# Value products on all four quarters of the TensorE array, in a small decoder on one core

## The diff under test

Heads 0 to 7 of a job go to bank Op as before; heads 8 to 15 go to bank AC (the two are now one tensor OA), and there each batch's result is written to the other batch's partitions. In what follows, columns 64 to 127 of y hold the other batch. The copy after the transpose of y is made in two parts, of which the second exchanges the two halves of the tokens. For an A job the maximum of each half of the heads is taken, the two tokens' maxima are exchanged by a small matmul with the identity, and y is rounded in two parts with two scales. For a D job the value projection gives its last 8 columns (n of heads 8 to 15) with the batches exchanged. In `plan`, `values` takes both banks and several costs are changed.

```diff
-        add("values", n, "tensor", 1.92, [...], "Op", [("norm", n)])
+        add("values", n, "tensor", 1.1, [...], "OA", [("norm", n)])
         if A:
-            add("yq", n, "vector", 1.06, [("norm", n)])
+            add("ymax", n, "vector", 0.3, [("norm", n)])
+            add("swap", n, "tensor", 0.15, [("ymax", n)], "Mp", [("yq", n)])
+            add("yq", n, "vector", 0.95, [("swap", n)])
-        add("yTin", n, "scalar", 0.32, [("yT", n), before("out")])
+        add("yTin", n, "scalar", 0.6, [("yT", n), before("out")])
...
+        return {"FU": ("FU0", "FU1"), "OA": ("Op", "AC")}.get(st[s][3], (st[s][3],))
...
             def project_values(n):
-                mm(Mp[:, 0:D + H], xnT[:, n % DEEP, :], w_v["D"], start=True, stop=True).then_inc(S["projv_mm"], 1)
+                mm(Mp[:, 0:D + 8], xnT[:, n % DEEP, :], w_v["D"][:, 0:D + 8], start=True, stop=True)
+                for a in range(2):
+                    ins = mm(Mp[64 * a:64 * a + 64, D + 8:D + H], xnT[:, n % DEEP, 64 - 64 * a:128 - 64 * a], w_v["D"][:, D + 8:D + H],
+                             start=True, stop=True)
+                ins.then_inc(S["projv_mm"], 1)
...
             def values(n):
                 fill("Op", (S["normed"], n + 1))
+                fill("AC", (S["normed"], n + 1))
...
-                for h in range(H):
-                    for a in range(2):
-                        c = slice(64 * a, 64 * a + 64)
-                        v = {...}[L]
-                        ins = mm(Op[c, w * h:w * h + w], pT[c, b, h, :], v, start=True, stop=True)
+                for i in range(H // 2):
+                    for r in range(2):
+                        h = 8 * r + i
+                        for a in range(2):
+                            c = slice(64 * a, 64 * a + 64)
+                            o = slice(64 * (a ^ r), 64 * (a ^ r) + 64)
+                            v = {...}[L]
+                            ins = mm(OA[o, r, w * i:w * i + w], pT[c, b, h, :], v, start=True, stop=True)
...
+            def swap_max(n):
+                i, b = nth(n, "A"), n % DEEP
+                fill("Mp", (S["swap_in"], i + 1))
+                pe.wait_ge(S["ymax_ready"], i + 1)
+                for a in range(2):
+                    ins = mm(Mp[64 * a:64 * a + 64, 0:2], ident[:, 64 - 64 * a:128 - 64 * a], ymax[:, b, :], start=True, stop=True)
+                ins.then_inc(S["swap_mm"], 1)
...
             def y_turned(n):
-                if kind[n] == "A":
-                    nc.scalar.activation(yintT[:, b, :], AC[:, 0:P], ACT.Copy, bias=-MAGIC).then_inc(S["yT_in"], 1)
-                else:
-                    copy(yT[:, b, :], (AC if OUT_BANK[kind[n]] == "AC" else Op)[:, 0:P]).then_inc(S["yT_in"], 1)
+                nc.scalar.activation(o[0:64, :], src[0:64, 0:P], ACT.Copy, bias=bias)
+                nc.scalar.activation(o[64:128, :].rearrange("p (a n) -> p a n", a=2),
+                                     src[64:128, 0:P].rearrange("p (a n) -> p a n", a=2)[:, ::-1, :], ACT.Copy, bias=bias)\
+                    .then_inc(S["yT_in"], 1)
...
+            def largest_y(n):
+                i, b = nth(n, "A"), n % DEEP
+                dve.wait_ge(S["normed"], n + 1)
+                v.tensor_reduce(ymax[:, b, :], y[:, b, :, :].rearrange("p (r h) c -> p r (h c)", r=2), X, ALU.max,
+                                apply_absolute_value=True).then_inc(S["ymax_ready"], 1)
...
             def quantise_y(n):
-                quantise(y[:, b, :, :].rearrange("p h c -> p (h c)"), ygam[:, b, :], small[:, 1:2], yint[:, b, :])\
-                    .then_inc(S["quantised"], 1)
+                v.tensor_tensor(ybig[:, :], ymax[:, b, :], Mp[:, 0:2][:, ::-1], ALU.max).then_inc(S["swap_in"], 1)
+                dve.wait_ge(S["swap_in"], i + 1)
+                link(v.tensor_scalar(ygam[:, b, :], ybig[:, :], 1e-8, 1.0 / 127.0, ALU.max, ALU.mult))
+                link(v.reciprocal(ybig[:, :], ygam[:, b, :]))
+                src = y[:, b, :, :].rearrange("p h c -> p (h c)")
+                for r in range(2):
+                    c = slice(64 * r, 64 * r + 64)
+                    ins = v.tensor_scalar(yint[:, b, c], src[:, c], ybig[:, r:r + 1], MAGIC, ALU.mult, ALU.add)
+                ins.then_inc(S["quantised"], 1)
```

More of the change, by code:

```diff
@@ L132, in stages @@
             add("exps", n, "scalar", 1.07, [("again", n), before("values")])
-        add("values", n, "tensor", 1.92, [("exps" if masked else "shift", n), L == "D" and ("add", n), A and ("qkvout", n),
-                                          L == "B" and ("tvin", t // 2), before("yT")], "Op", [("norm", n)])
+        add("values", n, "tensor", 1.1, [("exps" if masked else "shift", n), L == "D" and ("add", n), A and ("qkvout", n),
+                                          L == "B" and ("tvin", t // 2), before("yT")], "OA", [("norm", n)])
         add("norm", n, "vector", 0.33 if L == "D" else 0.62, [("values", n), before("yT"), L == "D" and ("nexp", n)])
         if A:
-            add("yq", n, "vector", 1.06, [("norm", n)])
+            add("ymax", n, "vector", 0.3, [("norm", n)])
+            add("swap", n, "tensor", 0.15, [("ymax", n)], "Mp", [("yq", n)])
+            add("yq", n, "vector", 0.95, [("swap", n)])
         ob = OUT_BANK[L]
         add("yT", n, "tensor", 0.1, [("yq" if A else "norm", n), before("out")], ob, [("yTin", n)])
-        add("yTin", n, "scalar", 0.32, [("yT", n), before("out")])
+        add("yTin", n, "scalar", 0.6, [("yT", n), before("out")])
         add("out", n, "tensor", 0.1 if A else 0.22, [("yTin", n)], ob, [("update", n)])
@@ L263, in banks @@
     def banks(s):
-        return ("FU0", "FU1") if st[s][3] == "FU" else (st[s][3],)
+        return {"FU": ("FU0", "FU1"), "OA": ("Op", "AC")}.get(st[s][3], (st[s][3],))
     events = [(t, 1, ()) for t in free_at.values()]
@@ L394, in build @@
         yint = sb("yint", [P, DEEP, D])
-        ygam = sb("ygam", [P, DEEP, 1])
+        ygam = sb("ygam", [P, DEEP, 2])
+        ymax, ybig = sb("ymax", [P, DEEP, 2]), sb("ybig", [P, 2])
         yT = sb("yT", [P, DEEP, P])
@@ L453, in build @@
         Qp = ctx.enter_context(nc.psum_tensor("Qp", [P, 512], F32))
-        Op = ctx.enter_context(nc.psum_tensor("Op", [P, 512], F32))
+        OA = ctx.enter_context(nc.psum_tensor("OA", [P, 2, 512], F32))
+        Op, AC = OA[:, 0, :], OA[:, 1, :]
         Mp = ctx.enter_context(nc.psum_tensor("Mp", [P, 512], F32))
-        AC = ctx.enter_context(nc.psum_tensor("AC", [P, 512], F32))
         dma_x, dma_text, dma_const, dma_param_a, dma_param = (sem(n) for n in (
@@ L473, in build @@
             "var_ready rstd_ready xn_ready xT_mm xT_in proj_mm projv_mm turn_mm took scores_mm shifted maxT_mm q_shifted again_mm "
-            "exps_ready pv_mm normed quantised yT_mm yT_in out_mm x_updated biased qkv_in rms_ready rms_in rotated added n_in").split()}
+            "exps_ready pv_mm normed quantised yT_mm yT_in out_mm x_updated ymax_ready swap_mm swap_in biased qkv_in rms_ready rms_in rotated added n_in").split()}
         C = {n: sem("C_" + n) for n in "var_ready rstd_ready xn_ready xT_mm xT_in logits_mm lg_in hot_ready rank_mm rank_took slot_ready "
@@ L847, in values @@
                 w = HD if L == "D" else AUG
-                for h in range(H):
-                    for a in range(2):
-                        c = slice(64 * a, 64 * a + 64)
-                        v = {"A": vtok[c, nth(n, "A") % 4, h % NG, :], "B": textv[c, t, h, :], "D": vn[c, b, HD * h:HD * h + HD]}[L]
-                        ins = mm(Op[c, w * h:w * h + w], pT[c, b, h, :], v, start=True, stop=True)
+                for i in range(H // 2):
[4 more added lines that the diff above has]
+                            o = slice(64 * (a ^ r), 64 * (a ^ r) + 64)
+                            v = {"A": vtok[c, nth(n, "A") % 4, h % NG, :], "B": textv[c, t, h, :], "D": vn[c, b, HD * h:HD * h + HD]}[L]
+                            ins = mm(OA[o, r, w * i:w * i + w], pT[c, b, h, :], v, start=True, stop=True)
                 ins.then_inc(S["pv_mm"], 1)
@@ L959, in _ @@
             pieces = dict(xT=turn_x, proj=project, turn=turn, scores=scores, maxT=turn_max,
-                          again=scores_again, projv=project_values, tk=text_keys, tv=text_values, values=values, yT=turn_y, out=project_out,
+                          again=scores_again, projv=project_values, tk=text_keys, tv=text_values, values=values, swap=swap_max, yT=turn_y, out=project_out,
                           text=turn_text, tnT=turn_tnorm, pT=turn_quarter, logits=logits, xgT=turn_rows, rank=rank,
@@ L1063, in y_turned @@
                     act.wait_ge(S["out_mm"], n - DEEP + 1)
-                if kind[n] == "A":
-                    nc.scalar.activation(yintT[:, b, :], AC[:, 0:P], ACT.Copy, bias=-MAGIC).then_inc(S["yT_in"], 1)
-                else:
-                    copy(yT[:, b, :], (AC if OUT_BANK[kind[n]] == "AC" else Op)[:, 0:P]).then_inc(S["yT_in"], 1)
```

(29 more changed lines are left out.)

## The computation

```python
x = x + L0_attn(layernorm(x))          # job A: 8-bit rounding per token, causal, softmax
x = x + L0_xattn(ctx, ctx, layernorm(x), mask)   # job B: softmax over the context
x = x + L0_ffn(layernorm(x))           # experts, two per token
x = x + L1_attn(layernorm(x))          # job D: causal, no softmax, scaled by n per head
...
def bitlinear(x, w, eps=1e-8):         # last step of A: y @ Wp
    gamma = maximum(max(abs(x), axis=-1, keepdims=True), eps) / 127.0   # one scale per token
    x_int = round(clip(x / gamma, -128.0, 127.0))
    ...
attn = softmax(scores)
y = einsum('bhqk,bhkd->bhqd', attn, v)       # the value products
y = y.transpose(0, 2, 1, 3).reshape(bsz, seqlen, dim)
return bitlinear(y, Wp)
```

## Baseline

| | before |
|---|---|
| time, median of 3 | 416.6 us |
| profiled execution: its own time / its span | 415.23 / 413.3 us |
| mean granted TensorE clock | 0.86 |
| TensorE busy (matmul) | 320.9 us, 78%, 4632 instructions |
| VectorE busy | 245.1 us, 59%, 794 |
| ScalarE busy | 173.0 us, 42%, 492 |
| GpSimd busy | 157.7 us, 38%, 185 |
| chain of waits, largest share by line | TensorE value products (line 852), 11% |

### One profiled run, no edit

One profiled execution on the slowest core, in us unless ns is written; L12 is line 12 of the kernel. 1 busy time (PEld: TensorE's weight loads), 2 busy tenths in 40 slices (PEclk: granted clock), 3 DMA queues, 4 the chain that ended last, 5 costly groups with the idle time before them and its releaser, 6 DMA issues.

```text
span 413.3 us, 12144 instructions
## 1 busy us (share of the span) xinstructions
PE 320.9 (78%) x4632; PEld 258.3 (63%) x4632; DVE 245.1 (59%) x794; ACT 173.0 (42%) x492; POOL 157.7 (38%) x185
## 2 busy tenths in 40 slices
PE   0389999999999886978887769998873786966433
PEld 0122478776778475977777668997862576944233
DVE  4943557777877672459222246433659876567863
ACT  1145833333622131343444437764454477314320
POOL 5146314115611710328543386303638524101430
PEclk9999999988998686798999999999995585776565
DMA  8900000000000161086777775634511000000000
GB/s 303 399 31 0 2 4 4 3 3 4 3 3 3 40 238 40 8 267 218 220 253 249 200 226 193 233 96 147 155 68 44 7 14 2 15 2 2 0 13 13
DMA packets 19722, 38.48 MB, mean 93 GB/s; under 512 B 2129, under 2 KB 13009, under 8 KB 19538
## 3 DMA queue, kind: packets, MB, share of 16 engines
q1 hardware_dynamic: 17458, 34.62, 25.4%
q0 software_dynamic: 1024, 2.10, 1.7%
q10 hardware_dynamic: 1184, 0.99, 0.7%
HBM read 29.98 MB, written 7.73 MB: 91 GB/s over the span
## 4 chain that ended last, share of the span: by engine, by line
PE 56%; DVE 12%; DMA 11%; issue 10%; ACT 4%; SPq 3%; POOL 3%; ACTq 0%; DVEq 0%; POOLq 0%
PE Op L852 11%; PE FU L671 8%; DMA wbuf<-in_w 5%; PE Sp L781 5%; PE FU L795 4%; PE AC L680 4%; PE Mp L955 3%; PE Qp L726 2%; PE FU L747 2%; DMA xg<-xg 2%; PE FU L745 2%; DMA text<-in_ctx 2%; PE Sp L795 2%; PE Mp L822 1%; SPq L513 1%
## 5 line engine op out<-in xcount | busy, mean ns | idle before, releaser
L671 PE MATMUL FU<-xgT,wbuf 128*128 128x128 f32 x480 | 66.1, 288 | 7.1 <-DMA wbuf<-in_w 6.3
L563 POOL TENSOR_TENSOR hh<-hh,uu 128x256 f32<-128x256 f32 x60 | 43.6, 731 | 64.2 <-DVE hh L1463 63.6
L671 PEld LDWEIGHTS FU<-xgT,wbuf 128*128 128x128 f32 x480 | 60.3, 200 | 9.8 <-DMA wbuf<-in_w 8.4
L557 POOL TENSOR_TENSOR rstd<-powed,minus_half 128x1 f32<-128x1 f32 (+1 forms) x36 | 22.1, 617 | 99.7 <-DVE powed L1170 80.6
L1463 DVE SCALAR_TENSOR_TENSOR hh<-th,FU 128x256 f32<-128x256 f32 x60 | 24.9, 420 | 52.1 <-ACT uu L974 52.1
L557 POOL TENSOR_TENSOR rms<-rms,minus_half 128x20 f32<-128x20 f32 x8 | 28.3, 3542 | 35.0 <-DVE rms L1258 35.0
L984 ACT ACTIVATE th<-FU 128x256 f32<-128x256 f32 x60 | 23.1, 386 | 43.9 <-PE FU L671 43.8
L680 PE MATMUL AC<-wbuf,hh 128*128 128x128 f32 x240 | 33.4, 284 | 4.1 <-POOL hh L563 4.0
L680 PEld LDWEIGHTS AC<-wbuf,hh 128*128 128x128 f32 x240 | 30.0, 197 | 5.5 <-issue 3.5
L1311 DVE TENSOR_REDUCE mpad<-Sp 128x8 f32<-128x512 f32 x32 | 20.6, 687 | 18.6 <-PE Sp L781 18.4
L1056 ACT ACTIVATE pT<-FU 128x1024 f32<-128x1024 f32 x16 | 16.4, 1025 | 26.2 <-PE FU L795 25.8
(11 more groups left out here) (257 smaller groups left out, 688.8 us busy)
## 6 DMA issues: line engine op xcount, KB each, us to landing
wbuf<-in_w SPq DMA_DIRECT2D x30, 768.0 KB, 4.4
xg<-zeros SPq DMA_DIRECT2D x2, 2048.0 KB, 14.9
xg<-xg SPq DMA_DIRECT2D x30, 64.0 KB, 3.1
yg<-ys SPq DMA_DIRECT2D x30, 64.0 KB, 4.2
params<-in_params SPq DMA_DIRECT2D x1, 1632.0 KB, 10.1
x<-in_x ACTq DMA_DIRECT2D x1, 512.0 KB, 4.3
text<-in_ctx SPq DMA_DIRECT2D x1, 512.0 KB, 6.7
out<-x SPq DMA_DIRECT2D x4, 128.0 KB, 1.8
```

What stands on the lines that cost most here:

```text
L557: return nc.gpsimd.tensor_tensor(o, base, exponent[:, 0:o.shape[1]], ALU.pow)
L563: nc.gpsimd.tensor_tensor(hh[:, u % NB, :], hh[:, u % NB, :], uu[:, u % NB, :], ALU.mult)\
L671: ins = mm(FU[:, v % 2, 256 * part + P * i:256 * part + P * i + P], wbuf[:, u % WB, c:c + P], xgT[:, u % 2, :], start=True, stop=True)
```

## Forecast, written ahead of the run

The prediction took TensorE to bound the kernel where the change acts first. It took 21 us saved, less 3 for added work and 9 for the bank, as 9 us net, from 416.6 to about 408; forecast 408.5 us, between 399 and 422.

## Timing with the edit

Slower: a run takes 6.2% more time than it did.

The changed kernel takes 445.44 us (median of 10 runs, 439.19 to 449.96), the kernel before in the same comparison 418.76 us (10 runs). The ratio is 1.062, 95% interval 1.055 to 1.069: slower by 6%, some 27 us, where 408.5 us was forecast. Executions of one kernel differ by up to 4% in time, the longer ones mostly at a lower granted clock, so where two kernels are compared on few runs, the fastest runs are compared too.

A forecast was written before the change was run, and what follows sets the result against it.

The forecast's parts named there:

- Four quarters halve the value products: Value products on TensorE: about 0.9 us less in each of 24 jobs, 14 us in A and B, 7 in D.
- The added copies, the exchange of maxima and the split projection: Second ScalarE copy per job, swap of maxima in A jobs, two more small D-job products: 3 us charged where they show.
- The next values would have to wait for the update of x: Bank AC in A and B jobs: next values, begun at 105.93, would wait for an update of x ending at 108.21.
- The order is planned anew: Bank AC under a newly planned order: a shorter hold possible but less slack; 5 us charged in A and B, 4 in D.
- The way to the other side: Values to update run almost one after another in AC, new order fits worse: about 423 us; slower by over 1% given 0.22.
- Its 7 us a job: Values, norm, turn, copies, projection and update in AC: some 7 us a job instead of the present 5 to 7.

## Review

### Why the prediction was wrong

The main cause of the 27 us loss is the order that the kernel plans for itself once its table of pieces is edited, while the urgencies stay those that fitted the old table. With the work of the kernel before, instruction for instruction, put into the new order, it took 466.28 us against 421.56. With the changed kernel's work kept and only its urgencies searched anew, it took 417.56 us against 445.44.

- *Four quarters halve the value products, 0.9 us in each of 24 jobs, 21 us in all.* Right. The three groups of value products went from 52.4 to 32.7 us, a job's from 1.97 to 1.05 us at full clock. With the order held fixed the new work was 17 to 21 us faster than the old in the order of the changed kernel, and 10 to 17 us in the order of the searched urgencies. The added copies, the exchange of maxima and the split projection, put at 3 us, are in those differences and were not measured apart.
- *The next values would have to wait for the update of x.* Wrong for the A and B jobs. The bank is free once its content has been read, so the planned order puts values, turns and projections of different jobs in between one another; the trace shows the value products of two B jobs, then two turns, then two projections, and no value products of an A or B job that waited for an update. In two D jobs they did, for 1.4 us, where it was 3.0 us before.
- *The order is planned anew, and that with the shared bank costs 5 us in the A and B jobs and 4 us in the D jobs.* This is the step that failed. It took the new order to be the old one with a few waits added. The new order alone, with the old work, took 45 us more. The old work with nothing but the claim of the second bank took 444.67 us, and in an order planned with the new pieces and costs but without that claim 452.79 us: either edit is enough. The D jobs, charged with 4 us, did not get longer (6.7 us from values to update before and after).
- *The way to the other side, an order that fits worse, about 423 us.* The mechanism was named, with a size too small by 22 us, and the range ended at 422 us. Its 7 us a job, from values to update, were too few: the A jobs took 16.6 us, where they had taken 10.0 before.

Where the time lies in the changed kernel: the A jobs are drawn out, by 6.6 us each in the mean, and their last update comes 22.6 us later. (It need not lie there in each bad order: with nothing but the claim of the second bank the A jobs took 11.7 us in the mean, and the kernel 444.67 us.) The B jobs come behind them and now share TensorE with the experts: in the plan only 2 of the experts' gate products stood ahead of the last B job's projection before, and 18 after. That job's update of x came at 210.8 instead of 170.9 us. The routing of the second half of the tokens depends on it: its table of slots came at 223.6 instead of 185.4 us, and the experts ended 26.8 us later (333.8 against 307.0), of 30.8 us between the spans. Beside the waits the matmuls got longer: the 4632 matmuls of the old work took 340.4 us in the new order instead of 320.9, the mean granted clock being 0.817 instead of 0.86. The same is seen in the changed kernel: its 4696 matmuls took 318.8 us at a mean clock of 0.822 in the planned order, and 302.6 us at 0.868 with searched urgencies. So its busy time barely fell below the 320.9 us of before, though 19.7 us of products had gone.

Why a good order does not bring the gain to the end stays open. With searched urgencies the new work took 417.56 us and the old 419.69, while TensorE was busy 302.6 us against 320.9 in the kernel before: what it saved it spent idle. The claim of a second bank is one candidate, and not a shown one. On the plan's clock, the end of the last piece by the planner's own costs, searches of the same length (33,000 random changes of urgencies) ended at 363.6 and 367.0 us for the changed kernel, and at 359.6 and 362.9 us when its values claimed one bank only. That is 1 to 7 us, where two searches of one table already differ by 3 us. A kernel without the claim would need one bank more than the eight that this one uses, or both halves in one bank, and was not run. The Trainium skill, in "TensorEngine Tiling (Array Packing)", section Restrictions and Gotchas, says that different row tiles can't access one PSUM bank at the same time. Both kernels already let the two row halves of the array write one bank in neighbouring instructions, each to its own partitions; whether all four quarters could share one, and how fast, no run here shows.

### What to carry to other kernels

Where a kernel plans its own order by urgencies fitted to one table of costs, a change of work is two changes: hold the order fixed to see the work, and fit the urgencies anew before judging the change. Run the planner on the new table before anything else: here its clock (the end of the last piece by its own costs) said 386.5 against 365.8 us, 21 of the 27 us that were lost. Then ask it what costs changed at random by 1% do: here, planned anew, they already took the old work from 365.8 to between 370.8 and 387.1 us by the same clock, which suggests that the old order was a good find and not a property of the work. The busy time saved on the fullest engine was not the gain: with the urgencies fitted anew TensorE was 18.3 us less busy, and the kernel was not measurably faster than before.

### What the runs showed of the hardware that had not been expected

The same 4632 matmuls took 19.5 us more when only the order in which they and the other engines' work were issued was changed (340.4 against 320.9 us busy), beside a mean granted clock of 0.817 against 0.86. Repeated runs of the kernel before had clocks between 0.838 and 0.867, those of the old work in the new order between 0.786 and 0.823. Busy time did not follow the mean clock strictly: the old work took 332.4 us at 0.854 in the order of the searched urgencies, and 323.4 us at 0.843 in its own searched order. The loss through waits thus came with a second one, here 19.5 of 46.5 us; that the clock is all of it is not shown.

Two quarters of the array took one 64x64 product with 9 columns every 31 ns (1.97 us for 64), four quarters one every 16 ns (1.05 us for 64), both at a granted clock of 1.00.
